# Decoder loop: GpSimd's two mask additions as two steps of the written order of turns

## Chip, cores, metric

One NeuronCore of a Trainium2 chip runs the whole program. The metric is device microseconds (us) of one execution, the median of several runs. The kernel before the change: 1872.39 us, median of 3 runs (1870.88 to 1875.31).

## What is computed

Four layers run one after the other on 16 sequences of 128 tokens, 256 channels each, all in float32: an RWKV block, a perceiver block, a transformer decoder block, and a second RWKV block. The change lies in the decoder. Its attention, cut to what matters:

```python
def attention(q, k, v, mask):
    scores = jnp.einsum('bhqd,bhkd->bhqk', q, k) / jnp.sqrt(jnp.float32(HD))
    scores = scores * mask - 10000.0 * (1.0 - mask)
    probs = jax.nn.softmax(scores, axis=-1)
    return jnp.einsum('bhqk,bhkd->bhqd', probs, v)

ln_out = layernorm(hidden_states, ln1_s, ln1_b)
ctx = merge_heads(attention(..., ltor_mask))       # self attention
x = hidden_states + ctx @ w_ao + b_ao
ln_out = layernorm(x, ln2_s, ln2_b)
ctx = merge_heads(attention(..., cross_mask))      # attention to the encoder's states
x = x + ctx @ w_co + b_co
ln_out = layernorm(x, ln3_s, ln3_b)
return x + gelu(ln_out @ w1 + b1) @ w2 + b2
```

With 16 heads, the scores of one sequence are 128 partitions by 2048 numbers.

## The kernel before

Each layer is a loop of four rounds; a round takes four sequences, one for each of four **streams** (0 to 3) with buffers of their own (`arena`, `sd`, `rs`, `xc`, `X`, numbered by stream in the order rows below, without a number in the trace). TensorE, VectorE, ScalarE and GpSimd each have a program, a Python generator for each layer, that yields at every step. `in_turns` (L126) draws the steps of the four streams in a fixed order, the string of stream numbers `TURNS` (L44), the same for all engines. So the place of every instruction in its engine's queue is set when the program is built, by the step in which its generator emits it. The streams are staggered by `BEHIND` (0, 2, 8 and 10 steps in the decoder): the last steps of a round's streams are drawn among the first steps of the next round. At run time, semaphores alone decide when an instruction starts, and each queue is served in order. TensorE's results go to eight PSUM banks, handed out by `BankRing`; TensorE waits until the bank's former result has been read.

A decoder pass over one sequence has 29 steps. For each of the two attentions (a = 0, 1):

- *norm*: VectorE subtracts the mean (L1272, writes `xc`), ScalarE squares, TensorE sums, ScalarE writes the variance to `sd`, GpSimd raises it to -1/2 (L1605, `rs`, 128x1; called the pow below), TensorE spreads it over the rows (L704), VectorE multiplies (L1278), ScalarE applies weight and bias and signals `normed`;
- the projections, and VectorE's copy of the values (L1424);
- step 4: the scores on TensorE into four banks; VectorE multiplies both halves (heads 0 to 7, heads 8 to 15; 128x1024 each) by the mask (L1505, L1507), each with a signal; GpSimd adds the mask's -10000 term to each half (L1666, L1669), each with the signal `half_added`;
- steps 5 and 6: `shift(0)` and `shift(1)` on VectorE: for one half each, wait for `half_added`, take the maximum (L1496), subtract it (L1498), signal `s_sub`;
- steps 6 and 7: TensorE transposes a half (L1004) after waiting for `s_sub`; ScalarE takes the exponential;
- the product with the values, the division by the sum (L1394, L1396), the output projection, the residual (L1408).

A third norm and the two-layer MLP follow; before the MLP's first product TensorE waits for `normed` of the third norm. All matrix products that a helper issues carry L683, all of ScalarE's instructions L1043.

In the decoder GpSimd does the pows and these additions and nothing else; it starts no DMA.

Of the kernel before, what the change touches and what calls it, by code (L numbers as in the profile page):

```python
# [339 lines left out]
def build_program(nc, x_in, ctx_in, state_in_, pmask_in, cross_in, ltor_in, const_in, rwkv0_in, perc_in, dec_in,  # L340
                  rwkv1_in, between, out):
    ring = BankRing()
    with ExitStack() as ctx:
# [172 lines left out]
        def done(h, q, name):  # L516

            engine, count = ring.taking[h.loop, q.s, name]
            return (q.act_took if engine == "A" else q.dve_took)(h, count - 1)
# [5 lines left out]
        def const(name, i=0, w=P, rows=slice(0, P)):  # L525
            a = CONST[name][0] + i * w
            return cst[rows, a:a + w]
# [16 lines left out]
        def wide(ap, k):  # L544

            n = ap.shape[-1]
            return ap.rearrange("p (o n) -> p o n", o=1).to_broadcast([ap.shape[0], k, n])
# [8 lines left out]
        def run(eng, programs):  # L556


            in_turns([lambda h, s, program=program: program(h, streams[s]) for program in programs], ring.steps,
                     lambda loop: range(1, ROUNDS))  # L560
# [1033 lines left out]
        @block.gpsimd  # L1594
        def _(pool):
            G = nc.gpsimd

            def rows(ap):
                return ap.rearrange("p c (b t) -> p (c b) t", b=GB)

            def norm(h, q, i, n, mean=True):
                if mean:
                    yield
                pool.wait_ge(*done(h, q, f"var{i}"))
                G.tensor_tensor(q.rs[:, 0:1], q.sd[:, 0:1], const("mhalf", w=1), ALU.pow).then_inc(q.inverted.sem, 1)  # L1605
                yield
                yield

            def rwkv(h, q):
                yield from norm(h, q, 0, 0)  # L1610
                yield

                for n in range(5):
                    pool.wait_ge(*done(h, q, f"maa.{n}"))
                    G.tensor_tensor(rows(q.xf[n]), rows(q.tmp[n % 2]), q.xap[:, :, 1:T + 1], ALU.add).then_inc(  # L1615
                        q.xf_ready.sem, 1)
                    if n % 2:
                        yield
                yield
                yield  # L1620

                pool.wait_ge(*q.v_high(h))
                pool.wait_ge(*done(h, q, "v"))
                G.tensor_tensor(q.vlo[:, :, :], q.vv, q.vhi[:, :, :].bitcast(F32), ALU.subtract).then_inc(
                    q.v_low.sem, 1)
                yield

                pool.wait_ge(*done(h, q, "r"))
                pool.wait_ge(*done(h, q, "g"))
                G.tensor_tensor(q.ruk, q.rr, q.kk[h.loop], ALU.mult).then_inc(q.ruk_ready.sem, 1)  # L1630
                yield
                yield
                pool.wait_ge(*q.scanned(h, 0))
                G.tensor_tensor(q.kv[0], q.kv[0], wide(q.rr[:, 0], S8), ALU.mult).then_inc(q.r_state[0].sem, 1)  # L1634
                yield
                yield
                yield
                yield

                pool.wait_ge(*done(h, q, "gmean"))  # L1640
                G.tensor_tensor(q.yn, q.yc, q.g2, ALU.mult).then_inc(q.products.sem, 1)
                yield
                yield
                yield
                yield
                yield from norm(h, q, 1, 2)
                for _ in range(2):
                    yield

            def perceiver(h, q):  # L1650
                for _ in range(12):
                    yield
                yield from norm(h, q, 0, 0, mean=False)
                for _ in range(2):
                    yield

            def decoder(h, q):
                for a in range(2):
                    yield from norm(h, q, a, a)
                    yield  # L1660
                    for b in range(GB):
                        off = ltor_add[:, :] if a == 0 else q.mc_add[:, b, :]
                        pool.wait_ge(*q.half_masked(h, a))
                        if a == 1:
                            pool.wait_ge(*q.masks_ready(h))
                        G.tensor_tensor(q.tt[:, 0:NH // 2], q.tt[:, 0:NH // 2], wide(off, NH // 2), ALU.add).then_inc(  # L1666
                            q.half_added.sem, 1)
                        pool.wait_ge(*done(h, q, f"ds{a}.{b}"))
                        G.tensor_tensor(q.tt[:, NH // 2:], q.tt[:, NH // 2:], wide(off, NH // 2), ALU.add).then_inc(  # L1669
                            q.half_added.sem, 1)  # L1670
                        for _ in range(5):
                            yield
                    for _ in range(3):
                        yield
                yield from norm(h, q, 2, 2)
                for _ in range(2):
                    yield

            for q in streams:
                for signal in (q.xf_ready, q.v_low, q.inverted, q.ruk_ready, q.products, q.r_state[0], q.half_added):  # L1680
                    pool.sem_inc(signal.sem, signal.start)
            run(pool, [rwkv, perceiver, decoder, rwkv])


# [140 lines left out]
```

## Time and profile before

| what | value |
|---|---|
| median of 3 runs | 1872.39 us |
| the profiled execution's own time | 1878.66 us |
| its span on the core | 1876.9 us |
| mean granted TensorE clock | 0.935 of full |
| busy: TensorE matmul / weight load | 1662.0 us (89%) / 1463.8 us (78%) |
| busy: VectorE / ScalarE / GpSimd | 1107.7 us (59%) / 850.6 us (45%) / 521.1 us (28%) |
| chain that ended last, by engine | TensorE 72%, VectorE 15%, ScalarE 5%, issue 4%, GpSimd 2%, DMA 1% |

The profile is of one execution. A row of the timeline gives the start and the length of an instruction (or of a run of like ones, with their count), its line, output and inputs, and in brackets how long the engine had stood idle before it and which instruction's end released it. The decoder's four rounds lie between about 840 and 1400 us from the span's start, some 136 us each. The rows below are taken from the third round, but for two groups.

### The profile page before, as it was taken

To read this page: it belongs to the slowest core of one execution; us is meant where nothing else is said; L and a number is where in the kernel's file an instruction comes from. 1 tells how busy PE (TensorE), PEld (TensorE's weight loads), DVE (VectorE), ACT (ScalarE), POOL (GpSimd) and SP (SyncE) were. 2 spreads that over 40 slices of the span, in tenths; PEclk is the share of its full clock that TensorE was granted. 3 is DMA by queue.
4 is the path that set the end of the run, shared out by engine and by line. 5 is a ranking of instruction groups with operands and counts; after the bars stand their busy time and mean duration, and the time that the engine had idled before them with its cause. 6 is when DMAs were issued, how large, how long until landed. Compare 5 with 4: busy or idle time off the path is not lost.

```text
span 1876.9 us, 40767 instructions
## 1 busy us (share of the span) xinstructions
PE 1662.0 (89%) x16416; PEld 1463.8 (78%) x16416; DVE 1107.7 (59%) x2214; ACT 850.6 (45%) x2058; POOL 521.1 (28%) x484
## 2 busy tenths in 40 slices
PE   4989898989999999998889889889888879898998
PEld 3787777878888888887778788788777668786877
DVE  2866768585534344444765755855864556858494
ACT  2343434424355554554555555556454333442533
POOL 1524243340000000002432522522522314334251
PEclk9998998989899999999999999999999779998999
DMA  4000000000300000000200001000000000000000
GB/s 165 1 22 4 18 8 7 19 9 27 123 14 28 14 28 14 11 24 10 80 10 28 6 12 30 2 15 19 2 10 7 4 10 13 7 19 4 21 1 12
DMA packets 33302, 40.34 MB, mean 21 GB/s; under 512 B 7776, under 2 KB 32480, under 8 KB 32608
## 3 DMA queue, kind: packets, MB, share of 16 engines
q1 hardware_dynamic: 33120, 37.76, 6.1%
q8 instruction: 133, 2.18, 0.5%
q14 instruction: 49, 0.40, 0.1%
HBM read 29.36 MB, written 8.39 MB: 20 GB/s over the span
## 4 chain that ended last, share of the span: by engine, by line
PE 72%; DVE 15%; ACT 5%; issue 4%; POOL 2%; DMA 1%; SPq 0%; DVEq 0%; POOLq 0%; ACTq 0%
PE ps L683 67%; ACT arena L1043 3%; PE ps L1004 3%; DVE arena L1342 3%; DVE arena L1331 2%; DVE arena L1498 2%; DVE mx L1496 1%; ACT sq L1043 1%; DVE X L1408 1%; PE ps L868 1%; PE ps L704 1%; DVE arena L1505 1%; DVE arena L1446 1%; POOL arena L1669 1%; DVE arena L1310 1%
## 5 line engine op out<-in xcount | busy, mean ns | idle before, releaser
L683 PE MATMUL ps<-arena,wa 128*128 128x128 f32 (+3 forms) x3968 | 519.6, 292 | 24.1 <-POOL arena L1630 9.0
L683 PEld LDWEIGHTS ps<-arena,wa 128*128 128x128 f32 (+3 forms) x3968 | 474.6, 198 | 52.6 <-ACT arena L1043 16.1
L683 PE MATMUL ps<-arena,wb 128*128 128x128 f32 (+3 forms) x3584 | 472.1, 292 | 20.0 <-POOL arena L1630 7.4
L683 PEld LDWEIGHTS ps<-arena,wb 128*128 128x128 f32 (+3 forms) x3584 | 426.1, 197 | 50.3 <-issue 24.5
L1043 ACT ACTIVATE arena<-ps 128x256 f32<-128x256 f32 (+5 forms) x480 | 261.3, 558 | 390.4 <-PE ps L683 291.3
L1605 POOL TENSOR_TENSOR rs<-sd,cst 128x1 f32<-128x1 f32 x128 | 84.6, 661 | 962.0 <-ACT sd L1043 962.0
L1342 DVE TENSOR_TENSOR_SCAN arena<-arena 128x256 f32<-128x256 f32 x256 | 192.5, 752 | 8.8
L683 PE MATMUL ps<-arena 128*32 128x128 f32 (+2 forms) x3584 | 143.5, 299 | 10.6 <-ACT arena L1043 4.9
L1043 ACT ACT_TABLE_LOAD x105 | 134.7, 1283 | 8.4 <-issue 3.4
L683 PEld LDWEIGHTS ps<-arena 128*32 128x32 f32 (+1 forms) x3584 | 109.9, 145 | 35.3 <-issue 22.9
L1615 POOL TENSOR_TENSOR arena<-arena 128x256 f32<-128x256 f32 x160 | 126.4, 809 | 35.9 <-DVE arena L1310 32.5
L683 PEld LDWEIGHTS ps<-cst,sq 128*128 128x128 f32 x640 | 88.4, 199 | 41.8 <-issue 24.2
L1331 DVE TENSOR_TENSOR arena<-arena,ps 128x254 f32<-128x254 f32 x256 | 102.7, 401 | 23.8 <-PE ps L683 22.0
L1043 ACT ACTIVATE arena<-ps,wb 128x128 f32<-128x128 f32 x224 | 68.6, 372 | 99.7 <-DVE arena L1437 62.9
L1043 ACT ACTIVATE sq<-xc 128x256 f32<-128x256 f32 x128 | 52.8, 412 | 132.1 <-DVE xc L1272 116.0
L1634 POOL TENSOR_TENSOR arena<-arena 128x1024 f32<-128x1024 f32 x32 | 75.6, 2362 | 133.3 <-DVE arena L1342 133.3
L683 PE MATMUL ps<-cst,sq 128*128 128x1 f32 (+1 forms) x640 | 92.7, 253 | 22.4 <-ACT sq L1043 19.6
L1278 DVE TENSOR_TENSOR arena<-xc,ps 128x256 f32<-128x256 f32 x112 | 46.7, 417 | 99.3 <-PE ps L704 99.2
L1004 PE MATMUL ps<-cst,arena 128*128 128x128 f32 x512 | 79.5, 308 | 20.7 <-DVE arena L1498 15.2
L1043 ACT ACTIVATE arena<-arena,wa 128x128 f32<-128x128 f32 x160 | 70.1, 486 | 56.6 <-DVE arena L1278 56.5
L1498 DVE TENSOR_TENSOR arena<-arena,mx 128x1024 f32<-128x1024 f32 x64 | 89.6, 1400 | 2.2
L1043 ACT ACTIVATE sd<-ps,cst 128x1 f32<-128x1 f32 (+1 forms) x160 | 42.4, 265 | 100.7 <-PE ps L683 100.1
(106 smaller groups left out, 2194.1 us busy)
## 6 DMA issues: line engine op xcount, KB each, us to landing
between<-X SPq DMA_DIRECT2D x48, 128.0 KB, 1.7
xin<-between SPq DMA_DIRECT2D x48, 128.0 KB, 2.1
wa<-in_dec SPq DMA_DIRECT2D x1, 4369.0 KB, 13.4
cin<-in_ctx SPq DMA_DIRECT2D x32, 128.0 KB, 2.2
wb<-in_perc SPq DMA_DIRECT2D x1, 3723.0 KB, 18.4
wa<-in_rwkv SPq DMA_DIRECT2D x1, 2672.0 KB, 9.6
wb<-in_rwkv SPq DMA_DIRECT2D x1, 2672.0 KB, 9.4
xin<-in_x SPq DMA_DIRECT2D x16, 128.0 KB, 2.0
```

The lines of the kernel that those rows point to most:

```text
L683: return pe.matmul(o, lhsT, rhs, start=start, stop=stop, skip_group_check=True)
L704: return pe.transpose(o, per_token.to_broadcast([P, P]), const("ident"))
L868: m = pe.transpose(o[:, t], ca[:, t], const("ident"))
L1004: m = pe.transpose(o[:, n // 4, (n % 4) * T:(n % 4 + 1) * T], q.tt[:, NH // 2 * u + n, :], const("ident"))
L1043: return nc.scalar.activation(o, i, fn, **kw)
L1278: V.tensor_tensor(dst, q.xc[:, :, :], wide(tile_of(h, q, f"scale{i}")[:, 0:N], NC_), ALU.mult).then_inc(q.dve_took.sem, 1)
L1331: V.tensor_tensor(q.kv[c][:, 2 * j:2 * j + 2].rearrange("p j (b t) -> p j b t", b=GB)[:, :, :, 1:T], by_row(q.kk[h.loop][:, c])[:, :, 0:T ...
L1342: m = V.tensor_tensor_scan(both, q.ws[:, c].rearrange("p g t -> p (g t)"), both, 0.0, ALU.mult, ALU.add)
L1498: V.tensor_tensor(half(q.tt, u), half(q.tt, u), inner(half(q.mx, u), T), ALU.subtract).then_inc(q.s_sub.sem, 1)
L1605: G.tensor_tensor(q.rs[:, 0:1], q.sd[:, 0:1], const("mhalf", w=1), ALU.pow).then_inc(q.inverted.sem, 1)
L1615: G.tensor_tensor(rows(q.xf[n]), rows(q.tmp[n % 2]), q.xap[:, :, 1:T + 1], ALU.add).then_inc(q.xf_ready.sem, 1)
L1634: G.tensor_tensor(q.kv[0], q.kv[0], wide(q.rr[:, 0], S8), ALU.mult).then_inc(q.r_state[0].sem, 1)
```

## The change

GpSimd's decoder program yields between its two additions, and four times instead of five behind them. The first addition stays in step 4, the second moves to step 5; everything after stays in its step. No instruction is added or removed, and no other engine's program is touched.

```diff
                         G.tensor_tensor(q.tt[:, 0:NH // 2], q.tt[:, 0:NH // 2], wide(off, NH // 2), ALU.add).then_inc(
                             q.half_added.sem, 1)
+                        yield
                         pool.wait_ge(*done(h, q, f"ds{a}.{b}"))
                         G.tensor_tensor(q.tt[:, NH // 2:], q.tt[:, NH // 2:], wide(off, NH // 2), ALU.add).then_inc(
                             q.half_added.sem, 1)
-                        for _ in range(5):
+                        for _ in range(4):
                             yield
```

The queues of TensorE, VectorE and ScalarE are the same before and after. GpSimd's changes at three places of a round. The second addition is L1669 before and L1670 after; `ltor_add` is the mask's term of the first attention, `rs_3<-sd_3` a pow of stream 3.

**Place A**, GpSimd, early in a round: stream 0's first attention. The pow of stream 3 there belongs to the third norm of that stream's former sequence. Before:

```order
L1605 TENSOR_TENSOR rs_2<-sd_2,cst 128x1
L1666 TENSOR_TENSOR arena_0<-arena_0,ltor_add 128x1024
L1669 TENSOR_TENSOR arena_0<-arena_0,ltor_add 128x1024
L1605 TENSOR_TENSOR rs_3<-sd_3,cst 128x1
L1666 TENSOR_TENSOR arena_1<-arena_1,ltor_add 128x1024
```

After:

```order
L1605 TENSOR_TENSOR rs_2<-sd_2,cst 128x1
L1666 TENSOR_TENSOR arena_0<-arena_0,ltor_add 128x1024
L1605 TENSOR_TENSOR rs_3<-sd_3,cst 128x1
L1670 TENSOR_TENSOR arena_0<-arena_0,ltor_add 128x1024
L1666 TENSOR_TENSOR arena_1<-arena_1,ltor_add 128x1024
```

Stream 0's second addition has moved behind stream 3's pow.

**Places B and C**, GpSimd, in the middle of the round (stream 3's first attention, then the pow of stream 1's second norm) and at its end (second attention of streams 2 and 3; the pows are those of the third norm of streams 0 and 1). Before:

```order
L1666 TENSOR_TENSOR arena_3<-arena_3,ltor_add 128x1024
L1669 TENSOR_TENSOR arena_3<-arena_3,ltor_add 128x1024
L1605 TENSOR_TENSOR rs_1<-sd_1,cst 128x1
...
L1666 TENSOR_TENSOR arena_2<-arena_2 128x1024
L1669 TENSOR_TENSOR arena_2<-arena_2 128x1024
L1666 TENSOR_TENSOR arena_3<-arena_3 128x1024
L1669 TENSOR_TENSOR arena_3<-arena_3 128x1024
L1605 TENSOR_TENSOR rs_0<-sd_0,cst 128x1
L1605 TENSOR_TENSOR rs_1<-sd_1,cst 128x1
```

After:

```order
L1666 TENSOR_TENSOR arena_3<-arena_3,ltor_add 128x1024
L1605 TENSOR_TENSOR rs_1<-sd_1,cst 128x1
L1670 TENSOR_TENSOR arena_3<-arena_3,ltor_add 128x1024
...
L1666 TENSOR_TENSOR arena_2<-arena_2 128x1024
L1666 TENSOR_TENSOR arena_3<-arena_3 128x1024
L1605 TENSOR_TENSOR rs_0<-sd_0,cst 128x1
L1670 TENSOR_TENSOR arena_2<-arena_2 128x1024
L1605 TENSOR_TENSOR rs_1<-sd_1,cst 128x1
L1670 TENSOR_TENSOR arena_3<-arena_3 128x1024
```

At B the pow of stream 1 now stands ahead of stream 3's second addition. At C stream 2's second addition has moved behind stream 3's first and a pow, and stream 3's second behind the other pow.

## Rows read from the trace of the kernel before

**Rows 1.** Waits of the decoder, 840 to 1400 us: total us, times, longest.

```profile
PE ps L704 <- POOL rs L1605: 16.6, 4, 4.2
PE ps L1004 <- DVE arena L1498: 15.2, 8, 3.6
```

**Rows 2.** Timeline, GpSimd at place A: start, us, line, output<-inputs, [idle before<-releaser].

```profile
1142.66 2.36 POOL L1669 TENSOR_TENSOR arena<-arena,ltor_add 128x1024 f32<-128x1024 f32 x1
1149.27 0.74 POOL L1605 TENSOR_TENSOR rs<-sd,cst 128x1 f32<-128x1 f32 x1 [4.24 <-ACT sd L1043]
1151.72 2.36 POOL L1666 TENSOR_TENSOR arena<-arena,ltor_add 128x1024 f32<-128x1024 f32 x1 [1.72 <-DVE arena L1505]
```

**Rows 3.** Timeline, GpSimd at place C: stream 1's pow.

```profile
1241.61 0.55 POOL L1605 TENSOR_TENSOR rs<-sd,cst 128x1 f32<-128x1 f32 x1 [2.97 <-ACT sd L1043]
```

**Rows 4.** Timeline, VectorE at place A: stream 0's shift(1), stream 1's scores, stream 3's norm.

```profile
1147.12 1.22 DVE L1496 TENSOR_REDUCE mx<-arena 128x8 f32<-128x1024 f32 x1
1148.37 1.23 DVE L1498 TENSOR_TENSOR arena<-arena,mx 128x1024 f32<-128x1024 f32 x1
...
1150.41 1.23 DVE L1505 TENSOR_TENSOR arena<-ps,ltor 128x1024 f32<-128x1024 f32 x1 [0.81 <-PE ps L683]
...
1152.69 0.41 DVE L1278 TENSOR_TENSOR arena<-xc,ps 128x256 f32<-128x256 f32 x1
```

**Rows 5.** Timeline, ScalarE at place A: weight and bias of stream 3's third norm.

```profile
1153.13 0.88 ACT L1043 ACTIVATE arena<-arena,wa 128x128 f32<-128x128 f32 x2 [1.61 <-DVE arena L1278]
```

**Rows 6.** Timeline, TensorE at place A: MLP products of streams 2 and 3, 32 each.

```profile
1150.45 7.45 PE L683 MATMUL ps<-arena,wa 128*128 128x128 f32 x64
```

**Rows 7.** Windows of 2 us: busy PE, PEld, DVE, ACT, POOL; PEclk, DMA, GB/s.

```profile
1194.00:1196.00 2.00, 2.00 (x35) 1.78 (x28) 0.54 (x2) 0.88 (x2) 0.00 (x0) 0.50 0.03 8
1196.00:1198.00 2.00, 2.00 (x14) 2.00 (x13) 2.00 (x3) 0.51 (x1) 1.02 (x1) 0.65 0.00 0
```

**Rows 8.** Timeline, TensorE at place B: stream 1's norm, two transposed halves, stream 1's projections.

```profile
1193.46 0.29 PE L704 MATMUL ps<-cst,rs 128*128 128x128 f32 x1 [4.15 <-POOL rs L1605]
...
1195.49 2.87 PE L1004 MATMUL ps<-cst,arena 128*128 128x128 f32 x16
1198.20 2.00 PE L683 MATMUL ps<-arena,wa 128*128 128x128 f32 x16
```

**Rows 9.** Timeline, TensorE at place C: a transposed half, then stream 0's MLP.

```profile
1238.37 1.94 PE L1004 MATMUL ps<-cst,arena 128*128 128x128 f32 x8 [3.63 <-DVE arena L1498]
...
1242.83 4.88 PE L683 MATMUL ps<-arena,wa 128*128 128x128 f32 x32
```

**Rows 10.** Timeline, ScalarE at place B: the variance of stream 1.

```profile
1187.07 0.26 ACT L1043 ACTIVATE sd<-ps,cst 128x1 f32<-128x1 f32 x1
```

**Rows 11.** Timeline, GpSimd at place B.

```profile
1188.50 3.33 POOL L1669 TENSOR_TENSOR arena<-arena,ltor_add 128x1024 f32<-128x1024 f32 x1
1191.79 1.52 POOL L1605 TENSOR_TENSOR rs<-sd,cst 128x1 f32<-128x1 f32 x1
```

**Rows 12.** Timeline, VectorE at place B: two subtractions, stream 0's values, stream 1's norm.

```profile
1188.39 1.24 DVE L1498 TENSOR_TENSOR arena<-arena,mx 128x1024 f32<-128x1024 f32 x1
...
1190.79 2.12 DVE L1498 TENSOR_TENSOR arena<-arena,mx 128x1024 f32<-128x1024 f32 x1
1192.83 0.41 DVE L1424 TENSOR_TENSOR arena<-ps,wa 128x256 f32<-128x256 f32 x1
1193.79 0.42 DVE L1278 TENSOR_TENSOR arena<-xc,ps 128x256 f32<-128x256 f32 x1 [0.55 <-PE ps L704]
```

**Rows 13.** Timeline, VectorE at place C: stream 2's first subtraction.

```profile
1235.27 2.96 DVE L1498 TENSOR_TENSOR arena<-arena,mx 128x1024 f32<-128x1024 f32 x1
```

**Rows 14.** Timeline, place A in the first round: GpSimd's pow, then VectorE's stream 1 scores.

```profile
873.53 0.55 POOL L1605 TENSOR_TENSOR rs<-sd,cst 128x1 f32<-128x1 f32 x1 [6.38 <-ACT sd L1043]
...
877.17 1.22 DVE L1505 TENSOR_TENSOR arena<-ps,ltor 128x1024 f32<-128x1024 f32 x1 [4.83 <-PE ps L683]
```

**Rows 15.** Timeline, TensorE in the first round: stream 3's MLP product.

```profile
881.71 3.81 PE L683 MATMUL ps<-arena,wb 128*128 128x128 f32 x32 [0.79 <-DVE X L1408]
```

## The prediction, made before the changed kernel was run

> **What bounds the kernel now.** By the busy shares TensorE leads, so a change of GpSimd's queue can only count where TensorE stands waiting, directly or over VectorE, for something that GpSimd hands over. I therefore read the waits first, of the decoder alone, then the timelines of the four engines around the three places where the order changes, and last the granted clock there. The waits name two such places [rows 1]: TensorE waits four times, 4.2 us at most and 16.6 in all, for a pow of GpSimd (once a round, place B), and eight times, 15.2 in all, for a subtraction of VectorE, of which the long ones, up to 3.6, lie at place C. At place A nothing waits today: that is where the danger is. All engines serve their queues in order, so everything behind a late instruction is late with it.
>
> **Place A: a wait that is new.** Today stream 0's second addition starts at 1142.66 and is over by 1145.02, and GpSimd then idles 4.24 us until stream 3's variance lets the pow start at 1149.27 [rows 2]. That variance comes from ScalarE and TensorE and hangs on nothing that the change touches. Behind the pow, the addition can start at 1149.8 at the earliest (without a disturbance a pow takes 0.55, as in [rows 3]) and ends about 1152.15, 7.1 us later than now. VectorE wants that half at 1147.12 [rows 4], so it stops there for some 5.1 us. Its maximum and subtraction take 2.4 start to start (1.22 and 1.23, [rows 4]): from 1152.25 they run to about 1154.65, and only then come stream 1's scores (now 1150.41, when VectorE had been idle 0.81) and the multiplication of stream 3's norm (now 1152.69). Its distance of 2.28 behind the scores stays, so it starts near 1156.9: 4.2 later. ScalarE's weight and bias hang on it (now 1153.13 to 1154.01, [rows 5]), and TensorE's first MLP product of stream 3 hangs on these. That product is the second half of the row of 64 [rows 6], 1150.45 plus half of 7.45, so 1154.2: today it begins 0.2 after its operand is there, in time by a hair. The whole 4.2 us therefore becomes idle time of TensorE. Nothing later in the round can win it back, for the scores, the output projections and the variances of all streams come off TensorE's one queue behind that product.
>
> To this comes the clock. After TensorE's idle 4.15 us at place B the granted clock stood at 0.50, which is 1.2 GHz, for one stretch of 2 us and at 0.65 for the next [rows 7, 8]; that is 1.0 plus 0.7 us of lost work. I take the same 1.7 for A, whose gap is as long and comes, as that one does, after dense work. The low bound is 0; the high one is place C, where from 1238.37 into the product of 4.88 us (half of 7.45 at full speed, [rows 6]) some 7 us run at the low level [rows 9], so 3.5. A: 4.2 plus 1.7 is **+5.9 a round** (4.2 to 7.7).
>
> **Place B: a wait that shrinks.** Stream 1's variance is written by 1187.33 [rows 10], but its pow stands behind stream 3's second addition and starts at 1191.79 [rows 11]; TensorE idles 4.15 for it. After the change it stands behind the first addition alone, free at 1188.50. Here two engines get in each other's way: the addition of 1188.50 takes 3.33 instead of 2.36, and the excess is just the time until VectorE's subtraction (1188.39 plus 1.24) is over; VectorE's next one, from 1190.79, takes 2.12, until 1.08 after that addition's end; and the pow behind it takes 1.52 instead of 0.55 [rows 11, 12]. Read as one at a time, whoever came first, with VectorE next when it has waited: the pow starts at 1189.6 and ends at 1190.1, the second addition runs to 1192.4, and VectorE's subtraction, due at 1190.79, waits for it and ends at 1193.5 instead of 1192.91. So TensorE gets its pow 3.3 sooner, but the copy of stream 0's values moves from 1192.83 to 1193.45, and the multiplication of stream 1's norm, now at 1193.79, cannot come before 1193.8. TensorE's next transposes, now at 1195.49, need the bank which that copy empties: 1193.9. They come after a new gap of some 2.4 us; if it costs clock, as the gap there does today, they take 2.87 to 3.8, and stream 1's projections, now at 1198.20, start 0.5 to 1.4 sooner [rows 8]. At full clock it would be 2.2. I take **-0.9** (-2.2 to 0).
>
> The Trainium skill has this as a rule (SBUF — State Buffer, section Who interferes with whom): a VectorE instruction with two SBUF inputs and a GpSimd instruction that reads SBUF exclude each other, and the one that issues second is blocked until the first has finished. Here the trace agrees, with 3.33, 2.12 and 1.52 us; by the rule B brings what I take, and if the two ran side by side it would bring 3.6 (the last rival).
>
> **Place C: nearly nothing.** Stream 2's first subtraction, at 1235.27, is blocked by stream 3's second addition and takes 2.96 [rows 13]. Afterwards a short pow stands in that addition's place, and the subtraction ends near 1236.5 instead of 1238.23, so the transposes of 1238.37 [rows 9] come 1.7 sooner. But stream 2's second addition, now done ahead, runs only behind this subtraction, to about 1238.8, and VectorE's second pair, which today follows at 1238.5, starts 0.3 later. The MLP product of 1242.83 waits for a multiplication behind that pair. The pow now at 1241.61 [rows 3] gets its variance sooner by what the transposes gain, so the addition behind it is in time. I take **-0.3**, for a shorter stretch at low clock against a later second half; the bounds are -1.4 (the 4.88 at full clock) and +2.4 (stream 3's second addition starts just ahead of the second subtraction and holds it for a whole addition).
>
> **The sum.** The first round is milder at A: the pow is there at 873.53, the addition over at 876.4, the pair at 878.9, while stream 1's scores start at 877.17 today [rows 14]: 1.75 later at VectorE, and less at TensorE, whose product of 881.71 comes behind a VectorE stretch that itself waits for TensorE [rows 15]. I take 0.9 of the 0 to 1.75, and -0.9 and -0.3 for B and C: -0.3. The three other rounds: 5.9 - 0.9 - 0.3 = 4.7 each, 14.1. Together +13.8. The profiled execution took 1878.66 (span 1876.9), 6.3 above the median of the runs; the same sum on it gives 1892.5, and on the median of 1872.4 it gives **1886.2 us**. No instruction and no DMA is added, and the loops before and after the decoder keep their order, so I cost them at nothing.
>
> **Rivals.** *Heavier:* the low clock at A lasts as at C (7.7), B brings nothing, and at C the addition blocks the second subtraction (+2.4): 10.1 in three rounds and 0.9 + 2.4 in the first, +33.6, 1906. For it speaks that every idle stretch of TensorE beyond 3 us in these rows is followed by the low level; against it, that it needs three bad outcomes. *A wash:* A meets no low clock (4.2), B runs at full clock (-2.2), C too (-1.4): +0.6 three times and -2.7 in the first round, -0.9, 1871.5. Against it speak the 0.50 and 0.65 behind the gap of B [rows 7]. *Faster:* at B VectorE's subtraction gets ahead of, or runs beside, stream 3's second addition. It decides by whether that addition is at work before 1190.79. Then the subtraction ends at 1192.0, the copy and the multiplication follow at 1191.95 and 1192.3, the transposes start at 1192.4, stream 1's projections at 1194.6 instead of 1198.20: -3.6. With A at 4.2 and C at -1.4 a round gives -0.8, the first 0.9 - 3.6 - 1.4 = -4.1, together -6.5, 1866. Against it stands the 2.12 of [rows 12].
>
> **How the numbers follow.** A difference of about 0.2% (3.7 us) is what a measurement of this kernel can tell from none. The forecast, slower by 13.8, gets 0.68; taken alone it lies between 1877 and 1897 (A's clock cost of 0 to 3.5 moves it by some 5 either way in three rounds, B's and C's bounds by as much). The heavier case gets 0.12, the wash 0.12, faster 0.08. Slower is 0.68 + 0.12 = 0.80. The range for 8 in 10 reaches to the wash below and part of the way to the heavier case: 1872 to 1900.
>
> **What would show it.** In the new trace GpSimd's second addition at A starts right behind the pow (in the third round some 7 us later than the first addition's end), VectorE's maximum behind it shows an idle time of about 5 us released by GpSimd, three times, and TensorE's MLP product of stream 3 an idle time of about 4 released by ScalarE, with a granted clock of 0.5 to 0.65 after it. TensorE's wait for the pow at B shrinks from 4.15 to about 1, and a wait of some 2 for VectorE's copy of the values appears behind it. At C the wait of 3.63 halves. The prediction is wrong if TensorE shows no wait at A (then another engine had the slack), or if the round shortens at B by more than 2.2.

## The result, and the profile of the changed kernel

The changed kernel took **1884.17 us** in the median of 11 runs (1879.42 to 1894.8), the kernel before 1874.89 in 11 runs beside it (1864.79 to 1888.69). The ratio is 1.0064, interval 1.0042 to 1.0086: **slower by 12.0 us (7.9 to 16.1)**. The medians alone lie 9.3 apart; here and below, a difference that stands beside a ratio is the ratio's. The forecast was a sum of +13.8 and 1886.2 us.

| | before | after |
|---|---|---|
| median of the runs, us | 1874.89 | 1884.17 |
| profiled execution (span), us | 1878.66 (1876.9) | 1893.95 (1891.9) |
| decoder, first to last multiplication of scores (L1505), us | 506.53 | 517.70 |
| one round of it, the third, us | 136.61 | 139.98 |
| PE, DVE, ACT, POOL busy, us | 1662.0, 1107.7, 850.6, 521.1 | 1666.4, 1121.7, 851.6, 511.4 |

The two profiled executions differ by 15.3, of which the decoder holds 11.2; the rest lies in the other loops, and it is scatter (a second profile of the changed kernel, below, has a span of 1876.6 with a decoder of 518.55). So I compare decoders stretch by stretch, and whole times by their ratios.

The waits of the decoder in the changed kernel (engine, output and line, what was waited for: us in total, times, longest; L1666 and L1670 are now GpSimd's first and second addition):

```profile
PE ps L683 <- ACT arena L1043: 22.1, 28, 4.1
DVE mx L1496 <- POOL arena L1670: 21.4, 4, 6.5
PE ps L1004 <- DVE arena L1498: 16.9, 8, 4.1
PE ps L1004 <- DVE arena L1424: 6.7, 3, 2.2
PE ps L704 <- POOL rs L1605: 3.5, 4, 0.9
```

TensorE's wait for the pow shrank from 16.6 [rows 1] to 3.5, as B was to do. In return VectorE waits 21.4 for the second addition, four times, TensorE up to 4.1 for ScalarE, and a wait of 2.2 for the copy of the values (L1424) is new.

**Place A.** GpSimd, then VectorE, ScalarE and TensorE, in the timelines of the third round (start, us, what, [idle before <- releaser]):

```profile
1157.37 0.55 POOL L1605 TENSOR_TENSOR rs<-sd,cst 128x1 f32<-128x1 f32 x1 [6.56 <-ACT sd L1043]
1157.88 2.36 POOL L1670 TENSOR_TENSOR arena<-arena,ltor_add 128x1024 f32<-128x1024 f32 x1
```

```profile
1160.27 1.22 DVE L1496 TENSOR_REDUCE mx<-arena 128x8 f32<-128x1024 f32 x1 [4.97 <-POOL arena L1670]
1161.53 1.23 DVE L1498 TENSOR_TENSOR arena<-arena,mx 128x1024 f32<-128x1024 f32 x1
1162.67 1.22 DVE L1505 TENSOR_TENSOR arena<-ps,ltor 128x1024 f32<-128x1024 f32 x1
...
1164.93 0.41 DVE L1278 TENSOR_TENSOR arena<-xc,ps 128x256 f32<-128x256 f32 x1
```

```profile
1165.38 0.88 ACT L1043 ACTIVATE arena<-arena,wa 128x128 f32<-128x128 f32 x2 [5.75 <-DVE arena L1278]
```

```profile
1158.55 3.74 PE L683 MATMUL ps<-arena,wa 128*128 128x128 f32 x32
1166.31 6.28 PE L683 MATMUL ps<-arena,wa 128*128 128x128 f32 x32 [4.03 <-ACT arena L1043]
```

The chain reads from top to bottom: the addition comes behind the pow, VectorE stands 4.97 us for it, stream 1's scores and the norm's multiplication follow, then ScalarE, and TensorE stands 4.03. The MLP product behind that gap takes 6.28 where the same product ahead of it takes 3.74. The reason is in the clock column (the third number from the right) of the windows there:

```profile
1162.00:1164.00 2.00, 0.28 (x3) 0.09 (x1) 2.00 (x3) 0.00 (x0) 0.03 (x1) 1.00 0.00 0
1164.00:1166.00 2.00, 0.00 (x0) 0.00 (x0) 1.86 (x4) 0.62 (x2) 2.00 (x1) 0.66 0.00 0
1166.00:1168.00 2.00, 1.69 (x8) 1.69 (x9) 1.62 (x2) 1.54 (x2) 2.00 (x2) 0.50 0.29 91
1168.00:1170.00 2.00, 2.00 (x11) 2.00 (x11) 1.91 (x2) 0.00 (x0) 0.63 (x1) 0.50 0.03 8
1170.00:1172.00 2.00, 2.00 (x14) 2.00 (x14) 0.00 (x0) 1.14 (x4) 0.00 (x0) 0.63 0.00 0
```

It falls to 0.50 (1.2 GHz) as the gap ends and stays low for some 5 of the product's 6.28 us.

**Place B.** GpSimd, VectorE and TensorE in the third round:

```profile
1200.75 2.37 POOL L1666 TENSOR_TENSOR arena<-arena,ltor_add 128x1024 f32<-128x1024 f32 x1 [2.76 <-DVE arena L1505]
1203.07 1.53 POOL L1605 TENSOR_TENSOR rs<-sd,cst 128x1 f32<-128x1 f32 x1
1204.58 2.34 POOL L1670 TENSOR_TENSOR arena<-arena,ltor_add 128x1024 f32<-128x1024 f32 x1
```

```profile
1202.96 1.24 DVE L1498 TENSOR_TENSOR arena<-arena,mx 128x1024 f32<-128x1024 f32 x1
1204.12 1.21 DVE L1496 TENSOR_REDUCE mx<-arena 128x8 f32<-128x1024 f32 x1
1205.36 2.64 DVE L1498 TENSOR_TENSOR arena<-arena,mx 128x1024 f32<-128x1024 f32 x1
1207.92 0.41 DVE L1424 TENSOR_TENSOR arena<-ps,wa 128x256 f32<-128x256 f32 x1
```

```profile
1204.75 0.29 PE L704 MATMUL ps<-cst,rs 128*128 128x128 f32 x1 [0.87 <-POOL rs L1605]
...
1208.39 3.12 PE L1004 MATMUL ps<-cst,arena 128*128 128x128 f32 x16 [2.24 <-DVE arena L1424]
1211.30 2.50 PE L683 MATMUL ps<-arena,wa 128*128 128x128 f32 x16
```

The wait of 4.15 [rows 8] is 0.87 now. The second addition started 0.78 ahead of VectorE's subtraction of 1205.36, which took 2.64, the copy came late by that, and TensorE stands 2.24 instead.

**Place C.** GpSimd, VectorE and TensorE in the third round:

```profile
1248.32 0.55 POOL L1605 TENSOR_TENSOR rs<-sd,cst 128x1 f32<-128x1 f32 x1
1248.84 2.34 POOL L1670 TENSOR_TENSOR arena<-arena 128x1024 f32<-128x1024 f32 x1
```

```profile
1247.61 1.22 DVE L1496 TENSOR_REDUCE mx<-arena 128x8 f32<-128x1024 f32 x1
1248.87 3.39 DVE L1498 TENSOR_TENSOR arena<-arena,mx 128x1024 f32<-128x1024 f32 x1
```

```profile
1252.41 1.94 PE L1004 MATMUL ps<-cst,arena 128*128 128x128 f32 x8 [4.06 <-DVE arena L1498]
...
1256.84 3.75 PE L683 MATMUL ps<-arena,wa 128*128 128x128 f32 x32
```

The short pow does stand in the addition's old place, but stream 2's own second addition followed it at 1248.84, **0.03 us ahead** of stream 2's first subtraction, which therefore took 3.39 where it had taken 2.96 [rows 13]. TensorE's wait did not halve: 4.06 after 3.63 [rows 9].

Where the round's time went, by the starts of L1505 in VectorE's timeline. A is from stream 0's first multiplication to stream 2's, B from stream 3's first to stream 1's second, the last stretch from stream 3's second to the next round's first (it holds C and the round's start); the other stretches are equal within 0.02:

| decoder | A, first / third round | B, first / third | last stretch, rounds 1, 2, 3 | first to last |
|---|---|---|---|---|
| before | 44.08 / 38.40 | 21.25 / 19.89 | 42.06, 44.72, 44.54 | 506.53 |
| after | 44.77 / 44.87 | 19.03 / 18.92 | 42.54, 42.43, 42.41 | 517.70 |

A costs 6.5 in each of the three later rounds and 0.7 in the first, 20.2 in all; B gives 1.0 in three rounds and 2.2 in the first, -5.1; the last stretch gives 3.9. That is the 11.2. Of the first round's share little is sure: in kernels below that leave A joined, its A takes 44.2 to 45.6.

### The profile page after: what moved, and what is told of

Read it like the earlier page. It is cut to its first block, busy times and chain, and to the rows that moved or that the text cites. A ratio compares the mean times of both kernels' runs of the same rounds, so it can differ in the third digit from the quotient of the medians.

```text
span 1891.9 us, 40767 instructions
## 1 busy us (share of the span) xinstructions
PE 1666.4 (88%) x16416; PEld 1468.6 (78%) x16416; DVE 1121.7 (59%) x2214; ACT 851.6 (45%) x2058; POOL 511.4 (27%) x484
## 4 chain that ended last, share of the span: by engine, by line
PE 71%; DVE 16%; ACT 5%; issue 5%; POOL 1%; DMA 1%; SPq 0%; DVEq 0%; POOLq 0%; ACTq 0%
PE ps L683 66%; ACT arena L1043 4%; PE ps L1004 3%; DVE arena L1342 3%; DVE arena L1498 2%; DVE mx L1496 2%; DVE arena L1331 2%; ACT sq L1043 1%; DVE arena L1505 1%; DVE X L1408 1%; PE ps L868 1%; PE ps L704 1%; DVE arena L1507 1%; DVE arena L1446 1%; DVE arena L1310 1%
## 5 line engine op out<-in xcount | busy, mean ns | idle before, releaser
L683 PE MATMUL ps<-arena,wa 128*128 128x128 f32 (+3 forms) x3968 | 527.2, 294 | 34.0 <-ACT arena L1043 20.9
L683 PEld LDWEIGHTS ps<-arena,wa 128*128 128x128 f32 (+3 forms) x3968 | 480.2, 200 | 64.1 <-ACT arena L1043 28.8
L683 PEld LDWEIGHTS ps<-arena,wb 128*128 128x128 f32 (+3 forms) x3584 | 430.7, 198 | 50.9 <-issue 25.1
L1605 POOL TENSOR_TENSOR rs<-sd,cst 128x1 f32<-128x1 f32 x128 | 80.6, 630 | 976.5 <-ACT sd L1043 976.5
L1615 POOL TENSOR_TENSOR arena<-arena 128x256 f32<-128x256 f32 x160 | 131.2, 839 | 36.2 <-DVE arena L1310 32.9
L1331 DVE TENSOR_TENSOR arena<-arena,ps 128x254 f32<-128x254 f32 x256 | 102.6, 401 | 18.5 <-PE ps L683 16.9
L1004 PE MATMUL ps<-cst,arena 128*128 128x128 f32 x512 | 79.1, 307 | 31.4 <-DVE arena L1498 16.9
L1498 DVE TENSOR_TENSOR arena<-arena,mx 128x1024 f32<-128x1024 f32 x64 | 101.9, 1592 | 2.2
L1004 PEld LDWEIGHTS ps<-cst,arena 128*128 128x128 f32 x512 | 66.3, 159 | 36.9 <-issue 22.4
```

The source lines that it names most:

```text
L683: return pe.matmul(o, lhsT, rhs, start=start, stop=stop, skip_group_check=True)
L1004: m = pe.transpose(o[:, n // 4, (n % 4) * T:(n % 4 + 1) * T], q.tt[:, NH // 2 * u + n, :], const("ident"))
L1331: V.tensor_tensor(q.kv[c][:, 2 * j:2 * j + 2].rearrange("p j (b t) -> p j b t", b=GB)[:, :, :, 1:T], by_row(q.kk[h.loop][:, c])[:, :, 0:T ...
L1498: V.tensor_tensor(half(q.tt, u), half(q.tt, u), inner(half(q.mx, u), T), ALU.subtract).then_inc(q.s_sub.sem, 1)
```

## The experiments

### One place at a time

The theory is the forecast's: three places, each with its own price, A a loss and B and C gains. In GpSimd's decoder the change is kept at some places and undone at the others (a turn more between the two additions only there, and the old number of turns behind them elsewhere):

```
-                        yield
+                        apart = (q.s, a) in ((0, 0),)    # A alone
+                        if apart:
+                            yield
...
-                        for _ in range(4):
+                        for _ in range(4 if apart else 5):
```

B alone has (3, 0) in the tuple, C alone (2, 1) and (3, 1), B and C all three of these. The pairs are stream and head.

> The split at place A alone (stream 0, first attention). Theory (the three places add up): between the same landmarks on TensorE as in the changed kernel A costs 6.4 us in each of the last three rounds and about 0.9 in the first, so 17 to 20 in all against before (less by 1.5 a round if the low clock at the round's start goes too). TensorE's product of stream 3 idles 4.0 and takes 6.3. Rival (B and C bring nothing by themselves, the changed kernel's 11 or 12 us are all A): 11 to 12.

Measured: 1890.94 us, ratio 1.0077 (1.0048 to 1.0106), +14.4 us. The interval takes in both expectations, so the time does not separate them; the decoder does: 526.22, 19.7 more than before, with A at 44.86 in the third round, as in the changed kernel.

> The split at place B alone (stream 3, first attention). Theory: 1.0 us less a round, 4 in all, faster by 0.2%: TensorE's wait for the pow falls from 4.15 to 0.9, a wait of 2.2 for the copy of the values comes. Rival (VectorE's blocked subtraction takes all of it back): 0.

Measured: 1865.36, ratio 0.9941 (0.9917 to 0.9965), -11.1 us: a gain, and more than either expected. In the decoder (497.44) B is 18.92, so 1.0 better a round and 2.3 in the first, as in the changed kernel. The decoder is 9.1 shorter, of which B is 5.1. Nearly all the rest is the last stretch, where this kernel's edit changes no order: 42.31, 42.20 and 42.12 in place of 42.06, 44.72 and 44.54. TensorE at C, third round; the wait is that of before, the product behind it takes 3.88 in place of 4.88 [rows 9]:

```profile
1232.55 1.94 PE L1004 MATMUL ps<-cst,arena 128*128 128x128 f32 x8 [3.62 <-DVE arena L1498]
...
1237.00 3.88 PE L683 MATMUL ps<-arena,wa 128*128 128x128 f32 x32
```

> The split at place C alone (streams 2 and 3, second attention). Theory: 0.7 us less a round, 3 in all: VectorE's first subtraction is held longer (3.4 instead of 2.96), but the MLP product behind runs at full clock. Rival: the clock's return hangs on when the round began, so without A the low level lasts as before and C costs 0.4 a round, 2 more in all.

Measured: 1879.4, ratio 1.0009 (0.9985 to 1.0033): no difference, nearer to the rival. TensorE's eight waits for the subtraction sum to 16.9, as in the changed kernel, so the 0.03 us at C went to GpSimd here too.

> The change without place A. Theory: the sum of B and C, 1.7 us less a round, 7 less in all against before (0.36%), so faster than both kernels. Rival: nothing to gain, within 2 us of before.

Measured: 1865.3, ratio 0.9929 (0.9901 to 0.9957), -13.3 us: **faster than both kernels**, and the same as B alone within the intervals. The decoder is 497.85, with the whole of A's loss away.

In the decoders the parts add: A alone gives +19.7 and B with C -8.7, together +11.0 where the change has +11.2. In the whole times they add to +1 by the ratios and +4 by the medians, against +12 and +9, each part with an interval of some 5 either way: whether that is more than scatter is open, and it is not in the decoder.

The last stretch needs a word, since it moved in kernels that left it alone. Windows over whole last stretches, of before (second and third round) and of C alone (the same rounds); the clock is the third number from the right:

```profile
1094.32:1139.04 44.72, 37.79 (x347) 35.57 (x345) 21.32 (x33) 22.66 (x52) 9.17 (x7) 0.89 0.05 16
1231.11:1275.65 44.54, 37.76 (x347) 35.65 (x345) 21.32 (x34) 22.59 (x52) 9.17 (x7) 0.89 0.06 16
```

```profile
1093.88:1140.15 46.27, 39.06 (x347) 36.78 (x346) 23.21 (x33) 23.12 (x53) 9.14 (x7) 0.85 0.05 15
1233.13:1275.51 42.38, 34.88 (x347) 32.60 (x345) 23.10 (x33) 22.53 (x52) 9.14 (x7) 0.92 0.06 17
```

The two rows of each kernel are the same piece of program; the time goes with the mean clock, from 42.4 at 0.92 to 46.3 at 0.85 within C alone. TensorE's gap of 1.39 us at the round's start is there in every round, but the low level comes behind it in some rounds and not in others: before, in two of the three (0.64 and 0.51 in the windows of 1132 to 1136), in the changed kernel in none. A gain of 2 us there in one profile cannot be put down to an edit. Over all profiles it does go with the split at B. Of the nine last stretches without that split (before, A alone, C alone) six have the low level at the round's start and take 44.5 to 46.3; of the eighteen with it (two profiles each of the changed kernel and of its filled form below, B alone, B and C) none has it, and they take 42.1 to 42.7. By what path B, which lies far ahead in the round, bears on that level is not shown; in the kernels further below, which change more at B and C, it is there again in eight of fifteen.

### Is A's second part the clock?

TensorE fills the gap at A with work that nothing needs: 16 products of constants (32 records in the profile) into the PSUM tile that the MLP product then overwrites. The wait for ScalarE stays, only the idleness goes.

```
                 yield from norm(h, q, 2, 2, inputs=("o1",))
+                if q.s == 3:
+                    fill(h, q, "hid.0")
+                    for n in range(16):
+                        mm(fours(h, q, "hid.0")[:, n % 4], const("ident"), const("mean"))
                 pe.wait_ge(*q.normed(h, 2))
```

> The changed kernel, in which TensorE, while it waits at A for ScalarE's half of the normalised rows of stream 3, repeats the product that centres the rows of the identity, 16 times, into a PSUM tile that the real product overwrites (nothing of the result is changed). Theory (the 4.0 us gap at A costs twice: once as the wait, once as the low clock in which the MLP product behind it then runs): the waits stay (the multiplication of stream 0 to that of stream 1 stays 15.5 us in the later rounds), but the product behind the gap takes about 3.7 us in place of 6.3, so the stretch from stream 1's multiplication to stream 2's goes back from 29.35 to about 27.0; 2.3 a round in three rounds, -7 us against the changed kernel, about 1877. Rival (the product behind the gap is slow for a reason of its own, such as its operand or the two engines working beside it): the stretch stays at 29.35 and the time within 2 us of the changed kernel's.

Measured in the profile (third round at this place, TensorE, and the window in which the level had fallen before):

```profile
1156.37 3.74 PE L683 MATMUL ps<-cst 128*128 128x128 f32 x32
1160.61 3.84 PE L683 MATMUL ps<-arena,wa 128*128 128x128 f32 x32 [0.50 <-ACT arena L1047]
```

```profile
1160.00:1162.00 2.00, 1.50 (x13) 1.39 (x13) 1.48 (x3) 1.84 (x3) 2.00 (x2) 1.00 0.21 68
```

The first half of A stays (15.54 from stream 0 to stream 1, as without the fill), the product takes 3.84, the clock holds 1.00, and the second half takes 26.99 in place of 29.40 in the second round, 27.00 and 26.99 in place of 29.34 in the later ones. That part of the theory came out to the tenth. The whole time was 1883.32, ratio 1.0046 (1.0023 to 1.0068), which shows little of the 7, so both were run again side by side.

> The changed kernel once more, on the same chip as its filled form, so that the two are compared directly: 1884 to 1889 by its first measurement, 1.0064 of before.

> The changed kernel with TensorE filled at A, beside the unfilled one. Theory (the low clock behind A's gap is worth 2.35 us in each of the three later rounds, as the first filled profile shows, and the time follows the profile): 7 us less than the changed kernel on the same chip, in a ratio of about 0.996 between them. Rival (what the fill gives back at A is lost in later stretches, since the two medians measured so far, on different chips, are only 0.9 us apart): less than 2 us between them.

Measured: 1887.42 (ratio 1.0067, 1.0042 to 1.0093) for the changed kernel and 1884.61 (1.0042, 1.0024 to 1.0061) for the filled one. The means of 12 runs each differ by 3.3, with 0.0 to 6.5 as 95% bounds (drawing runs anew from the two sets). The decoders are 518.55 and 511.60, 6.9 less. So the low clock's 2.35 a round is shown at its place, and in the whole time its sign is likely and no more; the size there is about half, between theory and rival. The decoder's 6.9 already counts what is lost again inside it (B of the third round is 1.0 longer in both filled profiles), so what takes the other half lies outside the decoder or is scatter: the two profiles of the changed kernel alone spend 1374 and 1358 us there.

### Who gets in first at B and C

If B's new wait of 2.24 is only the order of two engines, then a wait of GpSimd for VectorE's first subtraction, ahead of its second addition, gives it back. To B alone is added:

```
                         pool.wait_ge(*done(h, q, f"ds{a}.{b}"))
+                        if (q.s, a) in ((3, 0),):
+                            pool.wait_ge(*q.s_sub(h, 2 * a))
```

> Splits at B alone, and GpSimd waits there for VectorE's first subtraction of stream 3 before its second addition. Theory (VectorE and GpSimd shut each other out on these full-width operations, and the order in which they get in is what the split leaves wrong at B): the first subtraction takes about 1.24 us in place of 2.64, the copy behind it comes 1.4 sooner, TensorE's wait for the copy falls from 2.2 to about 0.8 us and the low clock behind it goes; the stretch from stream 3's first multiplication to stream 0's second falls from 9.12 to about 7.7 and the next from 9.8 to about 9.1: 2.1 a round against the kernel with B alone, some -6 to -8 us in all, about 1858. Rival (the subtraction's length does not matter, since the second addition is then late and stream 3's second maximum waits): no gain, 0 to +1 us a round, 1865 to 1869.

Measured in the third round at B, VectorE and then TensorE:

```profile
1187.26 1.22 DVE L1498 TENSOR_TENSOR arena<-arena,mx 128x1024 f32<-128x1024 f32 x1
1188.40 0.42 DVE L1424 TENSOR_TENSOR arena<-ps,wa 128x256 f32<-128x256 f32 x1
```

```profile
1186.64 0.29 PE L704 MATMUL ps<-cst,rs 128*128 128x128 f32 x1 [0.87 <-POOL rs L1605]
...
1188.92 1.94 PE L1004 MATMUL ps<-cst,arena 128*128 128x128 f32 x16 [0.88 <-issue]
1191.55 2.02 PE L683 MATMUL ps<-arena,wa 128*128 128x128 f32 x16 [0.70 <-DVE arena L1507]
```

The subtraction takes 1.22, the two transposed halves 1.94 in place of 3.12, and B is 16.91 in every round: 2.0 less than with B alone and 3.0 less than before, as the theory had it. The time was 1859.97, ratio 0.9938 (0.9910 to 0.9966), the same as that of B alone (0.9941) within the intervals. Its decoder is 5.3 shorter (492.12), and would be some 9 shorter but for a last stretch of 45.63 at a clock of 0.81 in the second round.

At C the kernel has the split for stream 3 alone, (3, 0) and (3, 1) in the tuple, so that stream 2's second addition no longer comes just ahead of its subtraction:

> Splits for stream 3 alone, at B and at the second head's place (C), and not for stream 2 at C. Theory (at C the lock went to GpSimd's second addition of stream 2 by 0.03 us, and with stream 2 joined again the subtraction finds GpSimd idle or at the power): stream 2's first subtraction at C takes about 1.2 us or its 2.96 of before, and the MLP product of stream 0 comes up to 2 us sooner; the last stretch of a round, from stream 3's second multiplication to the next round's first, falls from 42.2 to about 40, so about -6 against B alone, 1859. Rival (C is decided by stream 2's additions, which are as before, and stream 3's lie off the path there): within 1.5 us of B alone, 1864 to 1867.

Measured: 1863.19, ratio 0.9949 (0.9927 to 0.9971), no better than B alone: the rival's time, though the theory's first step came true. TensorE at C in the third round:

```profile
1229.62 1.06 PE L1004 MATMUL ps<-cst,arena 128*128 128x128 f32 x8 [1.90 <-DVE arena L1498]
...
1232.34 1.94 PE L1004 MATMUL ps<-cst,arena 128*128 128x128 f32 x8 [1.15 <-DVE arena L1498]
1234.07 5.56 PE L683 MATMUL ps<-arena,wa 128*128 128x128 f32 x32
```

The subtraction is unblocked (1.23) and TensorE's wait halves, 1.90 for 3.63. But a second gap of 1.15 follows, the low level falls on the second and on the MLP product, which takes 5.56 for the 4.88 of [rows 9]; the last stretches are 42.77, 43.96 and 43.69 at mean clocks of 0.88, 0.84 and 0.88. The wait that was saved went into the clock, as far as these rows show.

> The two edits together: splits for stream 3 at both heads, with the wait for VectorE's first subtraction at B. Theory: the two gains add, about -4 a round against B alone, about 1851 to 1854. Rival: one of the two is nothing, and the time is that of the better one alone, 1858 to 1866.

> The best kernel so far (splits for stream 3 at both heads, and GpSimd's wait at B), on the same chip as its filled form below: 0.990 of before, 1853 to 1858.

Measured: 1854.64 (ratio 0.9902, 0.9872 to 0.9932), and again 1857.17 (0.9900, 0.9872 to 0.9928): **some 18.5 us faster than the kernel before**, the fastest of the study; that it beats B and C (0.9929) is likely by its decoder (488.72 and 491.00 against 497.85) but within the intervals. Of the two gains that were to add, B's 2.0 a round came and C's did not: the last stretches still spread from 40.73 (clock 0.96) to 43.63.

Last, the gaps at C are filled in that kernel, 16 products while TensorE waits for stream 2's first subtraction and 8 for stream 3's:

```
                             o = fill(h, q, f"dt{a}.{u}", 2)
+                            if a == 1 and u == 0 and q.s >= 2:
+                                for n in range((0, 0, 16, 8)[q.s]):
+                                    mm(o[:, n // 4 % 2, n % 4 * T:(n % 4 + 1) * T], const("ident"), const("mean"))
                             pe.wait_ge(*q.s_sub(h, 2 * a + u))
```

> The best kernel, in which TensorE, while it waits at C for VectorE's first subtraction of stream 2 (1.89 us) and then of stream 3 (0 to 1.15 us), repeats a product of constants 16 and 8 times into the PSUM tile that the transposed products then overwrite. Theory (the wait at C was shortened by the split, but what was left of it still brings the low clock, which returns most of the gain: the last stretch of a round took 40.7 to 43.1 us at mean clocks of 0.96 to 0.88): no low level behind C, the last stretch about 39.5 in every round, 2 to 3 us a round, some -8 in all, about 1847. Rival (the low level comes for another reason than the gap, or the streams behind C wait for VectorE anyway): 41 to 43 as before, the time within 2 us.

Measured: 1861.51, ratio 0.9916 (0.9889 to 0.9942): not faster, and 3.8 above the unfilled one beside it (0.4 to 7.1, drawn as above). TensorE at C, and the windows of the three last stretches:

```profile
1230.52 3.74 PE L683 MATMUL ps<-cst 128*128 128x128 f32 x32
1234.09 1.04 PE L1007 MATMUL ps<-cst,arena 128*128 128x128 f32 x8
...
1237.15 3.84 PE L683 MATMUL ps<-arena,wa 128*128 128x128 f32 x32 [0.65 <-ACT arena L1046]
1240.83 1.95 PE L683 MATMUL ps<-cst 128*128 128x128 f32 x16
```

```profile
961.35:1003.61 42.26, 38.33 (x395) 36.29 (x393) 21.49 (x34) 22.36 (x52) 8.21 (x7) 1.00 0.06 17
1092.63:1137.89 45.26, 41.46 (x395) 39.24 (x394) 21.48 (x33) 22.86 (x53) 8.23 (x8) 0.92 0.05 16
1227.04:1269.29 42.25, 38.33 (x395) 36.29 (x393) 21.48 (x33) 22.35 (x52) 8.22 (x7) 1.00 0.06 17
```

The mean clock is 1.00 in two of three, and in no round is the level low behind C, so the gap was the cause of C's low level (in the second round it came at the round's start instead, behind a gap of 1.39). But what the clock gave back was lost to the fill, and chiefly to its second part. The 16 products take 3.74, as the filled A had shown, in a gap of 1.9; still the MLP product behind starts only 0.13 later in the stretch than without the fill (10.11 us after its start, in place of 9.98) and takes 3.84 in place of 4.2 to 5.8. The 8 fill no gap at all. The gap of 1.15 lies ahead of stream 2's second half, and stream 3's first half, where the 8 stand, comes behind the MLP product, where the unfilled kernel has no gap (third round of its second profile; the product there runs from 1230.43 for 5.71):

```profile
1235.98 1.04 PE L1004 MATMUL ps<-cst,arena 128*128 128x128 f32 x8
```

So their 1.95 holds up the work behind them. What the 16 alone, or a fill of the right length, would bring was not tried.

## Why the prediction came right, point by point

- **Place A's wait: right.** VectorE was to stop some 5.1 us and TensorE 4.2. Measured: 4.97 and 4.03, with the first half of A 4.16 longer in the third round. That A carries the loss is shown by A alone and by B and C without it.
- **Place A's clock: right in kind, undersized.** The term was 1.7, from the gap at B. It is 2.35 a round by the fill. Behind B's gap the level was low in two windows of 2 us [rows 7], behind A's in three (0.50, 0.50, 0.63) and in the end of the gap itself (0.66), under TensorE work about as dense; why it lasts longer is not shown. The 2.35 lies within the bounds given (0 to 3.5). A came to 6.5 where 5.9 was forecast.
- **Place B: right.** -0.9 forecast, -1.0 measured in three rounds; in the first it was -2.2, for which I had taken the same -0.9. (Without the split B itself varies: 19.95 to 21.31 in C alone.) The wait for the pow fell to 0.87 (about 1 was forecast) and the new one for the copy is 2.24 (2.4). GpSimd waiting for VectorE turns the order round and makes it -3.0, so the rival *Faster* had its mechanism right and its price near (-3.6), and only the order against it.
- **Place C: the step failed.** "Afterwards a short pow stands in that addition's place, and the subtraction ends near 1236.5 instead of 1238.23": counted from its start it ended 0.4 later than before instead, since stream 2's own second addition came right behind that pow, 0.03 us ahead of the subtraction. I had put that addition behind the subtraction. That the total still came out near -0.3 for C (-0.7 up to the end of stream 0's MLP product in the third round) is luck: the low level there ended sooner, so that the product took 3.75 in place of 4.88. That is not C's doing, for in B alone, which leaves C as it was, the product takes 3.88. Beside B alone, the kernel with B and C has last stretches that are 0.2 to 0.3 longer (42.50, 42.38 and 42.39). So C's own price is a small loss, where a gain of 0.3 was forecast.
- **The round's start: not in the sum.** The last stretch gave 3.9 in all, and none of it is a gain of the order at C: it is the low level, which ends sooner behind C, and at the round's start does not come in the changed kernel's profiles. Both go with the split at B, as the profiles above have it. The prediction had no term for it.
- **The sum.** By the stretches of the decoder: A +20.2 (18.6 forecast), B -5.1 (-3.6), the last stretch -3.9 (-1.2 for C). The misses are of both signs and cancel: +11.2 in the profile and +12.0 in the runs against +13.8. That A costs more than B gives was foreseen; that the total comes within 2 us is luck.

## What to carry to other kernels

Before a producer's step is moved back in an in-order queue, find its first user at each place where the table of turns puts it, for one table holds good and bad moves: here the split loses 6.5 us a round at one place and gains 1.0 to 3.0 at another, and only by place is it a gain. Price a gap of TensorE as the gap plus the low clock behind it, and give that a range: two gaps of about 4 us in this decoder cost 1.7 (at B, an estimate from the rows) and 2.35 (at A). A shorter gap may bring the same low level, and then the gain is smaller than the wait that went. Before a gap is filled, see in the trace which instruction stands behind it.

## What was not expected of the hardware

- **A lead of 0.03 us decides.** At C the addition of 1248.84 held a subtraction of 1248.87 up for a whole addition (3.39 where 1.23 is usual). The Trainium skill (SBUF — State Buffer, section Who interferes with whom) says that of a VectorE instruction with two SBUF inputs and a GpSimd instruction that reads SBUF the second to issue is blocked until the first has finished. The runs agree at the places shown, with 2.64 at B when the subtraction issues second and 1.22 when GpSimd waits for it.
- **The rule reaches the smallest instruction.** The pow of one element a partition took 1.53 at B, 0.11 us behind a full subtraction, and 0.55 at C, where VectorE was at a maximum (L1496), which has one input.
- **TensorE's low level behind short gaps is not the same every time.** Behind 1.4 us at a round's start it came in some rounds and not in others of one execution, with the same program in the stretch, and cost 2 to 4 us each time; behind the 4.0 at A it came in all three later rounds. One mark goes with it: in the nine last stretches without a split at B, it came in just the six in which the low level behind C had lasted into the MLP product (4.6 to 5.1 us in place of 3.8). Where C's gap was shortened the mark fails (5.81 without it, in the kernel with the wait at B and stream 3's split), so what tells the two apart was not found.
